# Row tables for an expert gather: two products and a quarter of the one-hot tables change engines

## The chip, the cores and the metric

The kernel runs on one core of a Trainium2 chip as one program. The metric is the device time of one execution in microseconds (us). Before the change the median of three runs is 408.29 us (407.81 to 408.53). All durations below are from one profiled execution, which took 407.57 us in all; its profiled span is 405.8 us, so 1.8 us lie outside the span.

The engines are called as the profile calls them: PE (TensorE, matrix products; PEld is its loading of weights), DVE (VectorE), ACT (ScalarE), POOL (GpSimd), SP (SyncE, which issues most transfers). A name with a q at its end (DVEq) is that engine's sequencer.

## The reference, cut to what matters

Four layers stand one behind another, each added to its input `x` (32 x 64 tokens of 128 numbers): a spectral cross-attention, a mixture of experts over all experts, a masked cross-attention, and a mixture of experts in which each token takes its two best of eight experts. The change lies in the last one:

```python
logits = einsum('nc,ec->ne', xf, router_w)      # 2048 tokens, 8 experts
probs = softmax(logits, axis=-1)
top_w, top_i = top_k(probs, 2)
top_w = top_w / sum(top_w, axis=-1, keepdims=True)
comb = einsum('nk,nke->ne', top_w, one_hot(top_i, 8))
h = gelu(einsum('nc,ech->enh', xf, w1), approximate=False)
y = einsum('enh,ehc->enc', h, w2)
out = einsum('ne,enc->nc', comb, y)
```

## The kernel before, in words

The first three layers are not touched; they end at about 257 us of the span. The last layer doesn't compute all eight experts for each token. It sorts the 4096 pairs of token and chosen expert (2 choices x 2048 tokens) by expert into at most 39 tiles of 128 places, each tile of one expert, and works tile by tile: fetch 128 rows, transpose, up, gelu, down, scatter 128 rows.

For this it needs a list that says for each place of each tile which row of `normed` (the normed tokens in HBM) belongs there. The tokens stand on 128 partitions x 16 columns, so the pairs are 128 partitions x 32 columns (`NC`). The steps, nearly all on DVE, one behind another:

- From the router's choice (`sel`) PE counts ranks; DVE turns them into `spot`, the place of each pair in the sorted order, and splits it into a tile number `spot_hi` and a place in the tile `spot_lo` (L1123 to L1130). `settle()` waits until DVE's own steps are done.
- `one_hi` (L1132): for each pair a row of 40 numbers, 1 at its tile's number and 0 elsewhere, so 32 x 40 = 1280 elements for each partition, in bf16.
- The tile product (POOL, L586): `one_hi` times the column's number, into `row_hi[:, :, 0]`, 1280 elements.
- The partition product (DVE, L1134 and L1135): `one_hi` times a number that tells the partition and the choice, into `row_hi[:, :, 1]`, two instructions of 640 elements.
- `one_lo` (L1137): for each pair a row of 128 numbers, 1 at its place in the tile; four instructions, each for 8 columns (1024 elements). Each raises `ones_ready`.
- PE multiplies `one_lo` by `row_hi`, 64 matmuls that add up in one bank: a group of 16 for each 8 columns. A group waits for its `ones_ready`; the first waits for both products too (`row_hi_ready`, twice).
- DVE copies the 39 columns of the sum (L1142), turns them into the lists `from_i` and `to_i`, and raises `index_ready` (L1152). PE meanwhile runs three matmuls that nobody reads (`keep_busy`).
- POOL issues the gathers of the tiles (L582), the first eight at once, and then one gather and one scatter (L596) for each tile.

`one_lo`, `one_hi` and `row_hi` lie in one tensor that the trace calls `shared`. In the last layer POOL issues 39 gathers and 39 scatters in one queue, in order; the tile's matmuls, ACT's copy (L602) and gelu (L762), and DVE's copies (L1158, L1171) stand between a gather and its scatter. At the end SP loads the scattered rows back, and ACT and DVE add them to `X` with the shares of the two experts.

There is no planner: each engine runs its instructions in the order in which its block of the code has them, and semaphores join the engines.

Of the kernel before, what the change touches and what calls it, by code (L numbers as in the profile page):

```python
# [10 lines left out]
ALU = mybir.AluOpType  # L11
ACT = mybir.ActivationFunctionType
AX = mybir.AxisListType

P = 128
B, S, D = 32, 64, 128
TOK = B * S
NT = TOK // P
# [15 lines left out]
TOP = 2  # L34
NC = TOP * NT
ET = (TOP * TOK + NE * (P - 1)) // P
SKIP = 2 * TOP * TOK
NX = 8
EW = ET + 1
KEEP_AT = {2: 1, 3: 1, 5: 1, 6: 1, 33: 1, 34: 1, 35: 1, 36: 1}  # L40
NW = 4
ROUND = 1.5 * 2.0 ** 23
# [32 lines left out]
def build(nc, x_t, c_t, c_T, mask, w0, b0, dft, inv, ident, dcsel, gate0, up0, upb0, down0, downb0,  # L75
# [3 lines left out]
    with ctx:  # L79
        def sb(name, shape, dt=F32):  # L80
            return ctx.enter_context(nc.sbuf_tensor(name, shape, dt))

        def sem(name):
            return ctx.enter_context(nc.semaphore(name))
# [69 lines left out]
        def hid_at(i):  # L154
# [6 lines left out]
        ord_s = sb("ord_s", [P, P])  # L161
        bef_s = sb("bef_s", [P, P])
        tile_s = sb("tile_s", [P, NC])
        nth_s = sb("nth_s", [P, TOP])
        start_s = sb("start_s", [P, NT])
        all1 = sb("all1", [P, P])
# [16 lines left out]
        spot_lo = sb("spot_lo", [P, NC])  # L183
        one_lo = shared[:, 0:NC * P // 2].bitcast(BF16).rearrange("p (n k) -> p n k", n=NC)
        one_hi = shared[:, NC * P // 2:NC * (P + EW) // 2].bitcast(BF16).rearrange("p (n k) -> p n k", n=NC)
        row_hi = shared[:, NC * (P + EW) // 2:NC * (P + 3 * EW) // 2].bitcast(BF16).rearrange(
            "p (n a k) -> p n a k", n=NC, a=2)
# [17 lines left out]
        def tiles_at(at, n, shape):  # L205
# [57 lines left out]
        ld = {n: sem("ld_" + n) for n in (  # L263
            "x0", "x1", "x2", "x3", "c0", "c1", "c2", "c3", "cT", "mask", "w0", "b0", "dft", "inv", "ident", "dcsel",
            "gate0", "up0", "upb0", "down0", "downb0", "sel3", "attn1", "gate1", "w1", "w2", "tables")}
# [1 line left out]
        ranks_ready = sem("ranks_ready")  # L267
        expert_ready = sem("expert_ready")
        one_hi_ready = sem("one_hi_ready")
        row_hi_ready = sem("row_hi_ready")  # L270
        ones_ready = sem("ones_ready")
        rows_ready = sem("rows_ready")
        index_ready = sem("index_ready")
# [210 lines left out]
        def _(pool):  # L484
# [94 lines left out]
            def fetch(i):  # L579
                if i >= NX:  # L580
# [1 line left out]
                nc.gpsimd.indirect_dma_start(ex[:, i % NX], None, normed[:, :],  # L582
                                             bass.IndirectOffsetOnAxis(ap=from_i[:, i:i + 1], axis=0)).then_inc(ex_loaded[i % NX], 16)

            pool.wait_ge(one_hi_ready, 1)
            nc.gpsimd.tensor_tensor(row_hi[:, :, 0], one_hi, tile_s[:, :].unsqueeze(2).to_broadcast([P, NC, EW]),  # L586
                                    ALU.mult).then_inc(row_hi_ready, 1)
            pool.wait_ge(normed_stored, 16 * NG)
            pool.wait_ge(index_ready, 1)
            for i in range(NX):  # L590
# [1 line left out]
            for i in range(ET):  # L592
                if i >= 1 and i + NX - 1 < ET:
# [3 lines left out]
                                             None, bounds_check=TOP * TOK - 1, oob_is_err=False).then_inc(ey_stored[i % 4], 16)  # L597

        @block.scalar
        def _(act):  # L600
            def copy(dst, src):
                return nc.scalar.activation(dst, src, ACT.Copy)  # L602
# [14 lines left out]
            def exp_logits(k, lo, hi):  # L617
                act.wait_ge(ldif_ready, k + 1)
                nc.scalar.activation(lexp[:, lo:hi, :], ldif[:, lo:hi, :], ACT.Exp).then_inc(lexp_ready, 1)

            act.wait_ge(zeros_ready, 1)
            copy(shared[0:PR, :].rearrange("p (m n) -> p m n", n=GC),
# [2 lines left out]
            for j in range(NT):  # L625
                g, t = divmod(j, GT)
                if j + 1 < NT:
                    copy_spec(j + 1)
                if j == 14:
                    exp_logits(0, 0, NT // 2)  # L630
                act.wait_ge(kv_ready, j + 1)
                if t == 0 and g >= 2:
                    act.wait_ge(qkv_ready, g - 1)
                copy(kv[:, g % 2, :, t, :], kv_b[j % 2][:, :].rearrange("p (c d) -> p c d", d=QD)).then_inc(kv_copied, 1)
                if t == GT - 1:
                    act.wait_ge(q_ready, g + 1)
                    for c in range(4):
                        last = copy(left[:, g % 2, c, :].rearrange("p (t d) -> p t d", d=QD),
                                    q_b[:, :].rearrange("p (t c d) -> p c t d", c=4, d=QD)[:, c])
                    last.then_inc(q_copied, 1)  # L640
                if j == 3:
                    act.wait_ge(w0_ready, 2)
                    act.wait_ge(ld["sel3"], 16)
                    act.wait_ge(ld["ident"], 16)
                    copy(select, sel3_s[:, 0:NE].unsqueeze(2).to_broadcast([PT * CP, NE, P])).then_inc(select_ready, 1)
                    copy(id_b[:, :], id_s[:, :]).then_inc(id_b_ready, 1)
                if 4 <= j < 8:
                    b = 8 * (j - 4)
                    copy(V2[:, b:b + 8, :, :].rearrange("p b h c -> p b (h c)"),
                         zeros[:, 0:HP * VC].unsqueeze(1).to_broadcast([P, 8, HP * VC])).then_inc(v2_zeroed, 1)  # L650
                if j == 12:
                    copy_turned(0, 0)
                    copy_turned(0, 1)
# [71 lines left out]
            for n in range(NS + 6):  # L725
                if n < NS:
                    act.wait_ge(sdif_ready, n + 1)
                    if n >= 2:
                        act.wait_ge(prbT_ready, n - 1)
                    nc.scalar.activation(prb[:, n % 2, :], sdif[:, n % 2].rearrange("p a k -> p (a k)"), ACT.Exp,  # L730
                                         scale=-SCALE).then_inc(prb_ready, 1)
# [11 lines left out]
            for g in range(NG):  # L743
                copy_turned(2, g)
            exp_logits(2, 0, NT - GT)
            exp_logits(3, NT - GT, NT)
            nc.scalar.activation(table_s[:, 1:2], table_s[:, 0:1], ACT.Gelu)

            def copy_exT(i):
                act.wait_ge(exT_ready, i + 1)  # L750
                if i >= 2:
                    act.wait_ge(eh_up, i - 1)
                copy(exT[:, i % 2], ext_b[i % 2][:, 0:P]).then_inc(exT_copied, 1)
# [9 lines left out]
            for g in range(NG):  # L763
                act.wait_ge(Y_loaded[g], 16 * TOP)
                for t in range(g * GT, (g + 1) * GT):
                    last = nc.scalar.activation(Y[:, 1, t, :], Y[:, 1, t, :], ACT.Copy, scale=share[:, NT + t:NT + t + 1])
# [4 lines left out]
        def _(dve):  # L771
            steps = [0]

            def step(ins):
                steps[0] += 1
                ins.then_inc(dve_step, 1)

            def settle():
                dve.wait_ge(dve_step, steps[0])
# [38 lines left out]
            for v in (W0[:, 1, 0:2, :], kvw[:, 0, :, 4, :], kvw[:, 0, :, 7, :], kvw[:, 1, :, 0:2, :], kvw[:, 1, :, 4, :],  # L818
                      kvw[:, 1, :, 6, :]):
                last = nc.vector.tensor_scalar(v, v, -1.0, None, ALU.mult)  # L820
# [243 lines left out]
            for b in range(2):  # L1064
                last = nc.vector.memset(o_b[b][:, 0:P], 0.0)
# [16 lines left out]
            def row(v, n):  # L1082
                return v.unsqueeze(1).to_broadcast([P, n, v.shape[1]])

            def col(v, n):
                return v.unsqueeze(2).to_broadcast([P, v.shape[1], n])

            tt, ts, stt = nc.vector.tensor_tensor, nc.vector.tensor_scalar, nc.vector.scalar_tensor_tensor
# [40 lines left out]
            step(stt(spot_lo[:, :], spot_hi[:, :], -float(P), spot[:, :], ALU.mult, ALU.add))  # L1129
            step(ts(spot_hi[:, :], spot_hi[:, :], 1.0, None, ALU.add))  # L1130
            settle()
            tt(one_hi, row(ord_s[:, 0:EW], NC), col(spot_hi[:, :], EW), ALU.is_equal).then_inc(one_hi_ready, 1)  # L1132
            dve.wait_ge(one_hi_ready, 1)
            ts(row_hi[:, 0:NT, 1], one_hi[:, 0:NT], nth_s[:, 0:1], None, ALU.mult)  # L1134
            ts(row_hi[:, NT:NC, 1], one_hi[:, NT:NC], nth_s[:, 1:2], None, ALU.mult).then_inc(row_hi_ready, 1)  # L1135
            for n in range(0, NC, 8):
                tt(one_lo[:, n:n + 8], row(ord_s[:, :], 8), col(spot_lo[:, n:n + 8], P), ALU.is_equal).then_inc(ones_ready, 1)  # L1137
            for c in range(TOP):
                step(tt(chosen[:, c], pick[:, c], comb[:, :, 0:NE], ALU.mult))
# [33 lines left out]
            for g in range(NG):  # L1173
                dve.wait_ge(Y_loaded[g], 16 * TOP)
                for t in range(g * GT, (g + 1) * GT):
                    last = stt(X[:, t, :], Y[:, 0, t, :], share[:, t:t + 1], X[:, t, :], ALU.mult, ALU.add)  # L1176
# [8 lines left out]
        def _(pe):  # L1185
            def mm(dst, lhsT, rhs, start=True, stop=True, **kw):
                return nc.tensor.matmul(dst, lhsT, rhs, start=start, stop=stop, **kw)  # L1187
# [247 lines left out]
            def keep_busy(dst, times):  # L1435
                for _ in range(times):
                    mm(dst, id_s[:, :], up0_s[:, 0:GT, :].rearrange("p e d -> p (e d)"))
# [38 lines left out]
            for n in range(NS + 6):  # L1476
                if n in KEEP_AT:
                    if n >= 2:
                        pe.wait_ge(prbT_copied, min(NS, n - 1))
                    keep_busy(prbT_b[n % 2][:, :], KEEP_AT[n])  # L1480
                if n + 2 < NS:
# [32 lines left out]
            chosen_by = sel[:, :, :].rearrange("p e t -> p (e t)")  # L1514
            mm(rank_b[:, 0:P], bef_s[:, :], chosen_by)
            mm(rank_b[:, P:2 * P], all1[:, :], chosen_by).then_inc(ranks_ready, 1)
            pe.wait_ge(row_hi_ready, 2)
            for n in range(NC):
                if n % 8 == 0:
                    pe.wait_ge(ones_ready, n // 8 + 1)  # L1520
                for a in range(2):
                    last = mm(rows_b[:, 0:ET], one_lo[:, n, :], row_hi[:, n, a, 0:ET], start=(n == 0 and a == 0),
                              stop=(n == NC - 1 and a == 1))
# [122 lines left out]
```

## Time and profile before

| what | value |
|---|---|
| median of 3 runs | 408.29 us |
| profiled execution | 407.57 us, span 405.8 us |
| POOL gathers and scatters, L582 and L596 | 39 and 39, from 288.45 us on |
| from `one_hi` (L1132) to the first gather | 276.52 to 288.45 us |

The page gives the busy share of each engine over the whole span; for a change to one stage the timeline of that stage says more. A row of the timeline has the start, the duration (of several alike: from the first's start to the last's end), engine, line, operation, and behind it in brackets how long the engine had been idle and who ended the wait. The line of nearly all matmuls is L1187, since they are issued by one helper.

### The profile page before, as it was taken

How to read it: one execution, taken by the hardware profiler on the slowest of the kernel's cores; microseconds unless marked ns; L12 is line 12 of the kernel's file. 1: busy time of each engine (PE TensorE's matmuls, PEld its weight loads, DVE VectorE, ACT ScalarE, POOL GpSimd, SP SyncE). 2: the span in 40 equal slices, each digit the busy share in tenths (PEclk: the TensorE clock that was granted, in tenths of full speed). 3: DMA queues.
4: the chain of work that ended last, by engine and by line, in shares of the span. 5: the costliest groups of instructions: out<-in, count | busy, mean ns of one | idle time of the engine just before them, and what ended most of it. 6: DMA issues, size and time to landing. Idle time of an engine off the chain costs nothing.

```text
span 405.8 us, 8114 instructions
## 1 busy us (share of the span) xinstructions
PE 331.4 (82%) x2737; PEld 241.0 (59%) x2737; DVE 232.1 (57%) x704; ACT 176.3 (43%) x350; POOL 137.6 (34%) x170
## 2 busy tenths in 40 slices
PE   1998989889999999999999998711798887888710
PEld 1656557457666676664566665611498877777710
DVE  2737699497744624377677778589433333323206
ACT  8345423532484364445777773210044333333205
POOL 4111020120644521411200002202477777777730
PEclk9999999999999999999999999655699999999965
DMA  7910000000121332567333200200011111111236
GB/s 216 374 27 2 0 0 2 1 2 0 40 78 33 102 102 77 165 203 219 92 93 91 71 2 27 78 1 0 22 53 53 49 50 50 47 51 43 53 76 240
DMA packets 27177, 29.25 MB, mean 72 GB/s; under 512 B 4961, under 2 KB 21543, under 8 KB 26754
## 3 DMA queue, kind: packets, MB, share of 16 engines
q1 hardware_dynamic: 24642, 24.08, 19.3%
q0 software_dynamic: 2496, 4.66, 4.3%
q8 instruction: 23, 0.38, 0.4%
q14 instruction: 16, 0.13, 0.1%
HBM read 21.38 MB, written 7.80 MB: 72 GB/s over the span
## 4 chain that ended last, share of the span: by engine, by line
PE 26%; DVE 10%; issue 9%; POOL 8%; DMA 5%; ACT 1%; POOLq 0%; SPq 0%; DVEq 0%; ACTq 0%
PE bank L1187 18%; POOL arena L582 6%; PE bank L1444 5%; POOL expert_out L596 2%; DMA expert_out<-arena,to_i 2%; PE bank L1462 2%; DMA arena<-normed,from_i 2%; DVE shared L1137 1%; DMA shared<-expert_out 1%; PE bank L1296 1%; DVE X L1176 1%; DVE X L1181 1%; DVE shared L1134 1%; DVE stats L788 1%; DVE CT L805 0%
## 5 line engine op out<-in xcount | busy, mean ns | idle before, releaser
L602 ACT ACTIVATE arena<-bank 128x128 f32<-128x128 f32 (+1 forms) x71 | 23.1, 352 | 86.5 <-PE bank L1531 58.3
L545 POOL TENSOR_SCALAR veps<-mv 128x4 f32<-128x4 f32 x16 | 4.0, 252 | 151.2 <-DVE mv L791 151.0
L582 POOL DMA_INDIRECT arena<-normed,from_i x39 | 38.6, 989 | 19.6 <-issue 11.0
L596 POOL DMA_INDIRECT expert_out<-arena,to_i x39 | 39.3, 1008 | 11.9 <-issue 10.4
L1187 PE MATMUL bank<-arena 128*128 128x128 f32 x312 | 41.5, 276 | 0.0
L1187 PE MATMUL bank<-w_s,arena 128*128 x312 | 41.2, 275 | 0.0
L1187 PE MATMUL bank<-W,spec 128*128 128x128 f32 (+1 forms) x128 | 38.3, 443 | 1.8 <-ACT arena L602 1.8
L1171 DVE COPY arena<-bank 128x128 f32<-128x128 f32 x39 | 11.4, 291 | 48.4 <-DMA expert_out<-arena,to_i 35.3
L1187 PEld LDWEIGHTS bank<-w_s,arena 128*128 128x128 f32 x312 | 38.0, 192 | 0.1
L1187 PEld LDWEIGHTS bank<-arena 128*128 128x128 f32 x312 | 37.8, 191 | 0.0
L1187 PE MATMUL bank<-xT,up_s 128*128 128x512 f32 x72 | 37.7, 605 | 0.0
L762 ACT ACTIVATE arena<-bank 128x512 f32<-128x512 f32 x39 | 23.3, 597 | 24.7 <-PE bank L1187 24.7
L1158 DVE COPY arena<-w_s 128x512 f32 x39 | 21.0, 538 | 19.0 <-issue 12.1
L602 ACT ACTIVATE Ct<-bank 128x128 f32<-128x128 f32 (+1 forms) x80 | 28.2, 403 | 6.7 <-PE bank L1468 4.7
L1187 PEld LDWEIGHTS bank<-down_s,w_s 128*128 128x128 f32 x192 | 24.9, 192 | 7.6 <-issue 5.5
L730 ACT ACTIVATE qkv<-spec 128x512 f32<-128x512 f32 x32 | 20.2, 632 | 18.9 <-DVE spec L1043 18.9
L1187 PEld LDWEIGHTS bank<-W,spec 128*128 128x128 f32 x128 | 19.8, 198 | 11.6 <-issue 10.8
L1187 PE MATMUL bank<-down_s,w_s 128*128 128x128 f32 x192 | 25.8, 277 | 0.4 <-DVE w_s L969 0.4
L1531 PE MATMUL bank<-id_s,arena 128*128 128x128 f32 x39 | 12.1, 311 | 15.9 <-DMA arena<-normed,from_i 15.3
L1030 DVE TENSOR_REDUCE smax<-bank 128x8 f32<-128x512 f32 x32 | 21.8, 682 | 4.5 <-PE bank L1187 4.4
L688 ACT ACTIVATE w_s<-bank,upb_s 128x512 f32<-128x512 f32 x24 | 16.5, 687 | 17.3 <-PE bank L1187 17.2
L969 DVE TENSOR_TENSOR w_s<-w_s,bank 128x512 f32<-128x512 f32 x20 | 13.4, 678 | 16.4 <-ACT w_s L688 16.4
(204 smaller groups left out, 639.8 us busy)
## 6 DMA issues: line engine op xcount, KB each, us to landing
w_s<-in_w SPq DMA_DIRECT2D x2, 1024.0 KB, 5.4
shared<-expert_out SPq DMA_DIRECT2D x8, 256.0 KB, 5.1
stack<-w_s SPq DMA_DIRECT2D x8, 192.0 KB, 2.7
shared<-stack SPq DMA_DIRECT2D x16, 96.0 KB
stack<-arena SPq DMA_DIRECT2D x8, 192.0 KB, 4.6
arena<-stack SPq DMA_DIRECT2D x16, 96.0 KB
w_s<-in_w SPq DMA_DIRECT2D x2, 768.0 KB, 8.4
X<-in_x_t SPq DMA_DIRECT2D x4, 256.0 KB, 6.9
```

Of the source, the lines that this page charges most:

```text
L582: nc.gpsimd.indirect_dma_start(ex[:, i % NX], None, normed[:, :], bass.IndirectOffsetOnAxis(ap=from_i[:, i:i + 1], axis=0)).then_inc(ex_lo ...
L596: nc.gpsimd.indirect_dma_start(expert_out[:, :], bass.IndirectOffsetOnAxis(ap=to_i[:, i:i + 1], axis=0), ey[:, i % 4], None, bounds_check= ...
L602: return nc.scalar.activation(dst, src, ACT.Copy)
L688: nc.scalar.activation(hid_at(i), up_b[i % 2][:, :], ACT.Silu, bias=upb0_s[:, e:e + 1]).then_inc(hid_ready, 1)
L730: nc.scalar.activation(prb[:, n % 2, :], sdif[:, n % 2].rearrange("p a k -> p (a k)"), ACT.Exp, scale=-SCALE).then_inc(prb_ready, 1)
L762: nc.scalar.activation(ehT[:, i % 2], eup_b[i % 2][:, :], ACT.Gelu).then_inc(eh_ready, 1)
L969: nc.vector.tensor_tensor(hid_at(i), hid_at(i), spread_b[k % 2][:, :], ALU.mult).then_inc(scaled_ready, 1)
L1030: step(nc.vector.tensor_reduce(smax[:, n % 2, :], sv, AX.X, ALU.max))
L1158: nc.vector.tensor_copy(w1_now[:, i % NW], w1_s[:, expert, :, :].rearrange("p k h -> p (k h)")).then_inc(w1_taken, 1)
L1187: return nc.tensor.matmul(dst, lhsT, rhs, start=start, stop=stop, **kw)
L1444: last = nc.tensor.transpose(prbT_b[n % 2][:, j * P:(j + 1) * P], prb[:, n % 2, j * P:(j + 1) * P], id_s[:, :])
L1531: nc.tensor.transpose(ext_b[i % 2][:, 0:P], ex[:, i % NX], id_s[:, :]).then_inc(exT_ready, 1)
```

## The change

The tile product leaves POOL and becomes a tensor_tensor on DVE. The partition product leaves DVE and becomes two activations on ACT (Copy with a scale for each partition). Of the 32 columns of `one_lo`, the first 24 stay on DVE as three instructions; the last 8 (n = 24 to 31) are computed on ACT: eight activations of 128 elements write the distance |spot_lo - ordinal| of one column each, and one of 1024 elements turns the distances d into max(0, 1 - d), which is 1 where the place is met and 0 elsewhere. The semaphore `row_hi_ready` becomes two, the last group of matmuls waits for ACT's `last_ones_ready`, and a nop on DVE tells ACT that `spot_lo` is ready.

```diff
+LO_DVE = 24
@@ POOL
-            pool.wait_ge(one_hi_ready, 1)
-            nc.gpsimd.tensor_tensor(row_hi[:, :, 0], one_hi, tile_s[:, :].unsqueeze(2).to_broadcast([P, NC, EW]),
-                                    ALU.mult).then_inc(row_hi_ready, 1)
@@ ACT
+            def distance(n):
+                nc.scalar.activation(one_lo[:, n, :], ord_s[:, :], ACT.Abs, scale=-1.0, bias=spot_lo[:, n:n + 1]).then_inc(distances, 1)
...
             nc.scalar.activation(table_s[:, 1:2], table_s[:, 0:1], ACT.Gelu)
+            act.wait_ge(ld["tables"], 16 * 5)
+            act.wait_ge(spot_lo_ready, 1)
+            for n in range(LO_DVE, LO_DVE + 4):
+                distance(n)
+            act.wait_ge(one_hi_ready, 1)
+            for c in range(TOP):
+                last = nc.scalar.activation(row_hi[:, c * NT:(c + 1) * NT, 1], one_hi[:, c * NT:(c + 1) * NT], ACT.Copy,
+                                            scale=nth_s[:, c:c + 1])
+            last.then_inc(nth_hi_ready, 1)
+            for n in range(LO_DVE + 4, NC):
+                distance(n)
+            act.wait_ge(distances, NC - LO_DVE)
+            nc.scalar.activation(one_lo[:, LO_DVE:NC], one_lo[:, LO_DVE:NC], ACT.Relu, scale=-1.0,
+                                 bias=all1[:, 0:1]).then_inc(last_ones_ready, 1)
@@ DVE
             settle()
+            nc.vector.nop().then_inc(spot_lo_ready, 1)
             tt(one_hi, row(ord_s[:, 0:EW], NC), col(spot_hi[:, :], EW), ALU.is_equal).then_inc(one_hi_ready, 1)
+            tt(one_lo[:, 0:8], row(ord_s[:, :], 8), col(spot_lo[:, 0:8], P), ALU.is_equal).then_inc(ones_ready, 1)
             dve.wait_ge(one_hi_ready, 1)
-            ts(row_hi[:, 0:NT, 1], one_hi[:, 0:NT], nth_s[:, 0:1], None, ALU.mult)
-            ts(row_hi[:, NT:NC, 1], one_hi[:, NT:NC], nth_s[:, 1:2], None, ALU.mult).then_inc(row_hi_ready, 1)
-            for n in range(0, NC, 8):
+            tt(row_hi[:, :, 0], one_hi, col(tile_s[:, :], EW), ALU.mult).then_inc(tile_hi_ready, 1)
+            for n in range(8, LO_DVE, 8):
                 tt(one_lo[:, n:n + 8], row(ord_s[:, :], 8), col(spot_lo[:, n:n + 8], P), ALU.is_equal).then_inc(ones_ready, 1)
@@ PE
-            pe.wait_ge(row_hi_ready, 2)
+            pe.wait_ge(tile_hi_ready, 1)
+            pe.wait_ge(nth_hi_ready, 1)
             for n in range(NC):
-                if n % 8 == 0:
+                if n % 8 == 0 and n < LO_DVE:
                     pe.wait_ge(ones_ready, n // 8 + 1)
+                if n == LO_DVE:
+                    pe.wait_ge(last_ones_ready, 1)
```

DVE's queue from the last step of `spot_hi` to the copy of PE's sum, before. `shared<-ord_s,spot_hi` is `one_hi`, `shared<-shared,nth_s` the partition product, `shared<-ord_s,spot_lo` are the `one_lo` tables:

```order
L1130 TENSOR_SCALAR spot_hi<-spot_hi 128x32
L1132 TENSOR_TENSOR shared<-ord_s,spot_hi 128x1280 [waits dve_step]
L1134 TENSOR_SCALAR shared<-shared,nth_s 128x16x40 [waits one_hi_ready]
L1135 TENSOR_SCALAR shared<-shared,nth_s 128x16x40
L1137 TENSOR_TENSOR shared<-ord_s,spot_lo 128x1024 x4
L1139 TENSOR_TENSOR chosen<-pick,comb 128x128 x2
L1142 COPY rows_f<-bank 128x39 [waits dve_step,rows_ready]
```

The same stretch of DVE's queue now; `shared<-shared,tile_s` is the tile product:

```order
L1149 TENSOR_SCALAR spot_hi<-spot_hi 128x32
L1152 TENSOR_TENSOR shared<-ord_s,spot_hi 128x1280 [waits dve_step]
L1153 TENSOR_TENSOR shared<-ord_s,spot_lo 128x1024
L1155 TENSOR_TENSOR shared<-shared,tile_s 128x32x40 [waits one_hi_ready]
L1157 TENSOR_TENSOR shared<-ord_s,spot_lo 128x1024 x2
L1159 TENSOR_TENSOR chosen<-pick,comb 128x128 x2
L1162 COPY rows_f<-bank 128x39 [waits dve_step,rows_ready]
```

One table has moved ahead of the products, the two instructions of the partition product are gone, the tile product has come in, and two tables instead of four are left behind it.

ACT's queue at the same place before, between the last exponentials of the router and the first copies of the expert loop (`arena<-bank`):

```order
L619 ACTIVATE lexp<-ldif 128x32 [waits ldif_ready]
L747 ACT_TABLE_LOAD
L747 ACTIVATE table_s<-table_s 128x1
L602 ACTIVATE arena<-bank 128x128 [waits exT_ready] x2
L762 ACTIVATE arena<-bank 128x512 [waits eh_up]
```

And now:

```order
L621 ACTIVATE lexp<-ldif 128x32 [waits ldif_ready]
L752 ACT_TABLE_LOAD
L752 ACTIVATE table_s<-table_s 128x1
L624 ACTIVATE shared<-ord_s,spot_lo 128x128 [waits spot_lo_ready,ld_tables]
L624 ACTIVATE shared<-ord_s,spot_lo 128x128 x3
L759 ACTIVATE shared<-shared,nth_s 128x16x40 [waits one_hi_ready]
L759 ACTIVATE shared<-shared,nth_s 128x16x40
L624 ACTIVATE shared<-ord_s,spot_lo 128x128 x4
L765 ACTIVATE shared<-shared,all 128x1024 [waits distances]
L604 ACTIVATE arena<-bank 128x128 [waits exT_ready] x2
```

Eleven activations stand between the gelu's table load and the expert loop, and no further table load stands among them.

## Rows read from the trace of the kernel before

**Rows 1.** Page: the span, and busy time of each engine.

```profile
span 405.8 us, 8114 instructions
...
PE 331.4 (82%) x2737; PEld 241.0 (59%) x2737; DVE 232.1 (57%) x704; ACT 176.3 (43%) x350; POOL 137.6 (34%) x170
```

**Rows 2.** Chain that ended last, row tables: start, duration, engine, what.

```profile
278.05 2.56 DVE shared L1134
...
285.50 0.73 PE bank L1187 x16
287.63 0.82 issue
288.45 1.24 POOL arena L582
```

**Rows 3.** Timeline of the row tables, all engines.

```profile
276.31 0.17 DVE L1130 TENSOR_SCALAR spot_hi<-spot_hi 128x32 f32<-128x32 f32 x1
276.52 1.49 DVE L1132 TENSOR_TENSOR shared<-ord_s,spot_hi 128x1280 bf16<-128x1280 f32 x1
278.05 2.56 DVE L1134 TENSOR_SCALAR shared<-shared,nth_s 128x640 bf16<-128x640 bf16 x1
278.09 2.34 POOL L586 TENSOR_TENSOR shared<-shared,tile_s 128x1280 bf16<-128x1280 bf16 x1 [21.01 <-DVE shared L1132]
280.54 0.37 DVE L1135 TENSOR_SCALAR shared<-shared,nth_s 128x640 bf16<-128x640 bf16 x1
280.83 4.62 DVE L1137 TENSOR_TENSOR shared<-ord_s,spot_lo 128x1024 bf16<-128x1024 f32 x4
...
285.50 0.60 PEld L1187 LDWEIGHTS bank<-shared 128*128 128x128 bf16 x16 [0.54 <-DVE shared L1137]
285.50 0.71 PE L1187 MATMUL bank<-shared 128*128 128x39 bf16 x16 [0.42 <-DVE shared L1137]
...
287.32 0.19 DVE L1150 TENSOR_TENSOR from_i<-from_f,second 128x39 int32<-128x39 f32 x1
```

**Rows 4.** Groups by line on POOL, busy, mean ns, idle before and releasers.

```profile
L596 POOL DMA_INDIRECT expert_out<-arena,to_i x39 | 39.3, 1008 | 11.9 <-issue 10.4 <-DVE arena L1171 1.5
L582 POOL DMA_INDIRECT arena<-normed,from_i x39 | 38.6, 989 | 19.6 <-issue 11.0 <-DVEq L1152 8.0 <-PE bank L1531 0.3
```

**Rows 5.** Timeline of ACT: gelu's table, first tile, end.

```profile
268.52 0.20 ACT L747 ACTIVATE table_s<-table_s 128x1 f32<-128x1 f32 x1
291.99 0.28 ACT L602 ACTIVATE arena<-bank 128x128 f32<-128x128 f32 x1 [23.27 <-PE bank L1531]
...
395.64 1.28 ACT L766 ACTIVATE shared<-shared,share 128x128 f32<-128x128 f32 x4 [9.93 <-DMA shared<-expert_out]
```

**Rows 6.** Groups by line and shape on ACT.

```profile
L766 ACT ACTIVATE shared<-shared,share 128x128 f32<-128x128 f32 x16 | 5.1, 389 | 10.5 <-DMA shared<-expert_out 10.4
...
L602 ACT ACTIVATE bres<-sel_s 96x1024 bf16<-96x1024 f32 x1 | 1.1, 1069 | 0.0
...
L602 ACT ACTIVATE id_b<-id_s 128x128 bf16<-128x128 f32 x1 | 0.3, 322 | 0.0
```

**Rows 7.** Groups by line and shape on DVE.

```profile
L1137 DVE TENSOR_TENSOR shared<-ord_s,spot_lo 128x1024 bf16<-128x1024 f32 x4 | 4.6, 1210 | 0.0
...
L828 DVE TENSOR_TENSOR bres<-bias,bhi 96x640 f32<-96x640 f32 x1 | 0.8, 820 | 0.0
...
L1120 DVE TENSOR_TENSOR chosen<-pick,place 128x128 f32<-128x128 f32 x2 | 0.7, 370 | 0.0
```

**Rows 8.** Windows: busy of each engine, granted clock, DMA share, GB/s.

```profile
276.50:285.50 9.00, 2.12 (x48) 1.79 (x49) 8.94 (x8) 0.00 (x0) 2.34 (x1) 0.50 0.01 2
...
292.00:294.00 2.00, 1.29 (x10) 1.12 (x11) 0.00 (x0) 0.57 (x3) 1.39 (x3) 1.00 0.13 41
```

**Rows 9.** Timeline of the first scatter and the copy that releases it.

```profile
296.08 0.29 DVE L1171 COPY arena<-bank 128x128 f32<-128x128 f32 x1 [4.67 <-PE bank L1187]
...
298.78 1.02 POOL L596 DMA_INDIRECT expert_out<-arena,to_i  x1 [0.31 <-issue]
```

More of the change, by code:

```diff
@@ L269, in build @@
         one_hi_ready = sem("one_hi_ready")
-        row_hi_ready = sem("row_hi_ready")
+        tile_hi_ready = sem("tile_hi_ready")
+        nth_hi_ready = sem("nth_hi_ready")
+        spot_lo_ready = sem("spot_lo_ready")
+        distances = sem("distances")
+        last_ones_ready = sem("last_ones_ready")
         ones_ready = sem("ones_ready")
```

## The prediction

> **What bounds the kernel now.** I read the page first. Its line of busy shares [rows 1] sets no bound for this change: DVE is busy for 57% of the span and POOL for 34%, yet each has a stretch in which it alone counts. The chain of waits names them. In it the row tables stand on DVE, then come the last 16 matmuls of PE, then POOL's first gather [rows 2]. So from 276.5 to 288.45 us DVE sets the pace, with PE's last group behind it.
>
> The timeline of that stretch [rows 3] shows what DVE does there. `one_hi` starts at 276.52. L1134, the first half of the partition product, starts at 278.05 and takes 2.56 us, while L1135, the same instruction on the same number of elements, takes 0.37. The difference is that POOL's tile product runs from 278.09 to 280.43: L1134 ends 0.18 after it. So 2.19 us of L1134 are waiting beside POOL. The four tables follow and end at 280.83 + 4.62 = 285.45; the fourth group of PE starts at 285.50 and ends at 286.21. From there to the first gather at 288.45 it takes 2.24 us, which the change doesn't touch.
>
> What happens to a gain behind 288.45 is read from POOL's groups [rows 4]. Gathers and scatters are busy for 38.6 + 39.3 = 77.9 us, and of the idle time ahead of them 11.0 + 10.4 us are POOL's own issue. Without the one wait of 8.0 us for L1152, only 1.8 us are put down to other engines. The first scatter starts at 298.78, the copy that it needs ended at 296.37 [rows 9], 2.4 us before. So POOL works without a pause from the first gather to the last scatter, and an earlier first gather should move everything behind it by as much.
>
> ACT is idle from 268.72 to 291.99 [rows 5]: work put there costs nothing until PE waits for it.
>
> **The change, part by part.** I follow DVE's queue. An instruction that waits for nothing starts 0.07 us before the one ahead of it ends: four tables of 1.21 us [rows 7] take 4.62 in all [rows 3], a step of 1.14.
>
> - The nop. In L1152's place a nop raised its signal at 287.63 [rows 2], 0.12 us after the instruction ahead of it ended (287.51) [rows 3]; without one `one_hi` started 0.04 us after L1130's end (276.48). Bounds: nothing, and 0.15. I take 0.10, so `one_hi` starts at 276.62.
> - `one_hi`: 1.49 - 0.07 = 1.42. The table moved ahead of the products: 1.14. It also covers the wait for `one_hi_ready`, which stands behind it now.
> - The tile product on DVE: no tensor_tensor on DVE from bf16 by 1280 elements stands in the trace. `one_hi` has the same count and takes 1.49 [rows 3]. L828 takes 0.82 for 640 elements, from one bf16 and one float32 input [rows 7]; from the two, an element costs (1.49 - 0.82) / 640 = 1.05 ns and the start 0.15 us. Upper bound: L1120, which reads one input in large strides, takes 0.37 for 128 elements, that is 1.7 ns each, and by it the product takes 2.4. Lower bound: two elements in a step, 0.15 + 0.67 = 0.82. I take 1.49, since inputs and output are those of L828 and `one_hi` in type, and the output's pattern is the one that L1135 wrote. Step 1.42.
> - Two more tables: 1.14 + 1.21.
>
> Sum on DVE: 1.42 + 1.14 + 1.42 + 1.14 + 1.21 = 6.33, so DVE's last table ends at 282.95 instead of 285.45. PE's third group starts 0.05 later, at 283.00. What is late next is PE: the fourth group no longer waits for a table of DVE, but stands behind the third. Sixteen weight loads take 0.60 [rows 3], so it starts at 283.60 and ends at 283.60 + 0.71 = 284.31, against 286.21. The gain is 1.90 us. Both groups are priced at a granted clock of 0.50, the lower level of 1.2 GHz, which PE has all through this stretch [rows 8] and should keep, as it idles before it as before.
>
> Cover on ACT, where everything added must be done by 283.60. The nop's signal at 276.58 and 0.08 until another engine starts (POOL's L586 behind L1132) [rows 3] give 276.66. A distance reads 128 elements from SBUF with one operand for each partition: L766 is of that form, 0.389 each [rows 6], four in 1.28 [rows 5]. Four end at 277.95, `one_hi` at 278.11, so the products start at 278.19. An element costs (1.069 - 0.322) / 896 = 0.83 ns [rows 6], so a product of 640 takes 0.389 + 512 x 0.83 = 0.82, the two 1.55 with an overlap of 0.09. They are ready at 279.74, before the tile product at 276.62 + 1.42 + 1.14 + 1.49 = 280.67. Four more distances end at 280.95, the last activation starts 0.08 later and takes 1.07 + 0.07 = 1.14 [rows 6]: 282.17. That is 1.4 us early. Behind it on ACT stands the first copy of the loop, 291.99 less the gain, so nothing waits there.
>
> POOL loses 2.34 us of work that stood in a gap; nothing was queued behind it but the gathers, which wait for DVE's list. Bounds of the gain from the tile product alone: 1.02 at 2.4 us, 2.57 at 0.82.
>
> The Trainium skill's page "ScalarE: Activation LUTs" speaks against such a move in its section "Rules for kernel authors": products and relu belong on VectorE, which is up to about three times as fast for each bf16 element. By that rule both products and all four tables would stand on DVE, at 1.42 + 2 x 0.29 + 1.42 + 3 x 1.14 + 1.21 = 8.05 us against 8.93 before, a gain of 0.9 instead of 1.9. The rule counts the engine's time, and here the 23 idle microseconds of ACT [rows 5] decide.
>
> **The rivals.**
>
> - *The tile product runs at two elements in a step.* For it speaks a bf16 input and output; against it L828, which has a bf16 input too and goes at one [rows 7]. Gain 2.57, time 405.7. The Trainium skill's "VectorE: DVE Perf Modes", section "What auto-detection actually checks", wants every tensor 16-bit for this, and `tile_s` is float32; it lowers my chance for this rival.
> - *The tile product goes at the pace of strided reads.* L1120 shows such a pace; here only a number is repeated, as in `one_hi`. Gain 1.02, time 407.3.
> - *The gain is given back in the expert loop.* POOL starts earlier, but PE, whose clock is low until about 290 us and full from 292 on [rows 8], gets to full clock no earlier, or the first tiles come late for another reason. Against it: 2.4 us of slack before the first scatter [rows 9]. Gain 0, time 408.3.
> - *ACT ends last: slower.* Place: the fourth group, which waits for ACT's last activation. No row has an absolute value, or a bf16 source on ACT. From 276.66 the chain takes 5.51 us by the rows above; from 1.26 times as much the gain shrinks, from 1.6 times as much (end at 285.45) the change is slower than before. At twice the rows' durations ACT ends at 276.66 + 11.0 = 287.7, PE at 288.4, 2.2 us later than before: 410.5. Against it: distances, products and last step have rows of the same size on the same engine, and no table load is added.
>
> **How the numbers follow.** The sum is made against the profiled execution: 407.57 - 1.90 = 405.67. That execution is 0.72 us below the median of the runs shown, 408.29; on the median's scale the forecast is 406.4 us, 0.5% less. Chances: forecast 74%, two elements 6%, strided pace 8%, given back 7%, ACT last 5%. The range from 405.4 to 407.6 holds the first three, with some 0.3 us for the spread of the runs (407.81 to 408.53) at either end. What a measurement can tell from no change is about 0.2%, or 0.8 us: forecast and the rival of 405.7 are faster by more, the strided pace is on the line and counts half. Faster 84%, within 0.2% 11%, slower 5%.
>
> **What would show it.** In the changed kernel's timeline: `one_hi` about 0.1 us later than before against L1130; no DVE instruction of the row tables above 1.5 us; the tile product near 1.49; DVE's third table ending 6.3 us after `one_hi` starts; the third and fourth groups of PE back to back, about 1.3 us for both; ACT's last activation ended over a microsecond before the fourth group; the first gather 1.9 us earlier; and POOL's stretch from the first gather to the last scatter unchanged at 77.9 + 21.4 + 1.8 = 101 us. The prediction is wrong if PE's fourth group waits for ACT, if the tile product takes over 2 us, or if POOL's stretch grows by as much as its start moves.

## The result, and the profile after

The changed kernel takes 406.97 us, the median of 16 runs (404.65 to 408.08), beside 408.27 for the kernel before (16 runs, 407.27 to 409.38). The medians are 1.3 us apart; the ratio of 0.9963 [0.9946, 0.9980] is some 1.5 us. The forecast was 406.4 us, with a range from 405.4 to 407.6. Timed again in a later session (again_c below) the ratio was 0.9937 [0.9919, 0.9954], some 2.6 us less. The profiled execution took 405.44 us, against 407.57.

The page of the changed kernel, span and busy time of each engine, answers to [rows 1]:

```profile
span 403.6 us, 8124 instructions
...
PE 328.6 (81%) x2737; PEld 239.5 (59%) x2737; DVE 229.3 (57%) x702; ACT 181.4 (45%) x361; POOL 135.1 (33%) x169
```

POOL has one instruction less, the tile product, whose 2.34 us are most of the 2.5 us that it is less busy. ACT has 11 instructions and 5.1 us more, about what was put there. The shares tell nothing of the gain; the chain of waits of the changed kernel does (start, duration, engine, what), against [rows 2]:

```profile
275.89 1.49 DVE shared L1152
277.38 1.14 DVE shared L1153
278.52 1.40 DVE shared L1155
279.92 2.28 DVE shared L1157 x2
282.25 1.26 PE bank L1207 x32
284.90 0.82 issue
285.72 1.24 POOL arena L587
```

DVE still sets the pace, and neither ACT nor POOL stands in the row tables. PE's last two groups now stand on the chain as one block of 32 matmuls behind DVE's last table. From the start of `one_hi` to the first gather it takes 285.72 - 275.89 = 9.83 us, against 288.45 - 276.52 = 11.93.

The timeline of the same stretch, all engines, answers to [rows 3]:

```profile
275.57 0.17 DVE L1149 TENSOR_SCALAR spot_hi<-spot_hi 128x32 f32<-128x32 f32 x1
...
275.89 1.49 DVE L1152 TENSOR_TENSOR shared<-ord_s,spot_hi 128x1280 bf16<-128x1280 f32 x1
275.89 1.28 ACT L624 ACTIVATE shared<-ord_s,spot_lo 128x128 bf16<-128x128 f32 x4 [7.91 <-DVEq L1151]
277.30 1.22 DVE L1153 TENSOR_TENSOR shared<-ord_s,spot_lo 128x1024 bf16<-128x1024 f32 x1
277.42 1.55 ACT L759 ACTIVATE shared<-shared,nth_s 128x640 bf16<-128x640 bf16 x2 [0.24 <-DVE shared L1152]
278.43 1.48 DVE L1155 TENSOR_TENSOR shared<-shared,tile_s 128x1280 bf16<-128x1280 bf16 x1
278.87 1.26 ACT L624 ACTIVATE shared<-ord_s,spot_lo 128x128 bf16<-128x128 f32 x4
279.83 2.35 DVE L1157 TENSOR_TENSOR shared<-ord_s,spot_lo 128x1024 bf16<-128x1024 f32 x2
...
280.16 1.15 ACT L765 ACTIVATE shared<-shared,all 128x1024 bf16<-128x1024 bf16 x1
...
282.25 1.25 PE L1207 MATMUL bank<-shared 128*128 128x39 bf16 x32 [0.42 <-DVE shared L1157]
...
283.53 0.20 DVE L1162 COPY rows_f<-bank 128x39 f32<-128x39 f32 x1 [0.94 <-PE bank L1207]
```

Read it engine by engine. DVE goes from one table to the next with no instruction longer than 1.49. ACT works beside it and ends at 280.16 + 1.15 = 281.31, 0.87 before DVE's third table (279.83 + 2.35 = 282.18), and so before the group that needs its table. The row that says what PE waited for names DVE's L1157, not ACT. A useful length for what follows is the time from the start of `one_hi` to the copy of `rows_f`, "the row tables" below: 283.53 - 275.89 = 7.64 us here, 9.73 before. In all four traces of each kernel it was the same to 0.01.

### The profile page after: what moved, and what is told of

It reads as the page before. It is cut to its first block, busy times and chain, and to the rows that moved or that the text cites. A ratio compares the mean times of both kernels' runs of the same rounds, so it can differ in the third digit from the quotient of the medians.

```text
span 403.6 us, 8124 instructions
## 1 busy us (share of the span) xinstructions
PE 328.6 (81%) x2737; PEld 239.5 (59%) x2737; DVE 229.3 (57%) x702; ACT 181.4 (45%) x361; POOL 135.1 (33%) x169
## 3 DMA queue, kind: packets, MB, share of 16 engines
q0 software_dynamic: 2496, 4.66, 4.3%
## 4 chain that ended last, share of the span: by engine, by line
PE 26%; issue 10%; DVE 9%; POOL 8%; DMA 5%; ACT 1%; POOLq 0%; SPq 0%; DVEq 0%; ACTq 0%
PE bank L1207 18%; POOL arena L587 6%; PE bank L1464 5%; POOL expert_out L598 2%; PE bank L1482 2%; DMA expert_out<-arena,to_i 2%; DMA arena<-normed,from_i 2%; DMA shared<-expert_out 1%; DVE X L1196 1%; PE bank L1316 1%; DVE stats L807 1%; DVE X L1201 1%; DVE shared L1157 1%; DVE CT L824 1%; PE bank L1488 0%
## 5 line engine op out<-in xcount | busy, mean ns | idle before, releaser
L1207 PE MATMUL bank<-W,spec 128*128 128x128 f32 (+1 forms) x128 | 37.4, 435 | 1.8 <-ACT arena L604 1.8
```

## The experiments

**How steady is the gain, and what makes the two medians differ?** The row tables explain 2.09 less 0.11 for the nop, that is 1.98 us, while the medians differ by 1.3 in the first session and 2.6 in a later one. Three theories. A: the stage always gives 2.0, and the rest is the runs' own spread, before the row tables and behind the loop. (For again_a and again_b, A was on record with another source of the rest: first tiles that are late where PE's clock comes up late.) B: the row tables themselves vary, as ACT or PE is sometimes late. C: the change makes the loads at the end later, and so loses part of the gain. Both kernels were run again unchanged, the changed one three times and the one before three times.

> The changed kernel once more, for a second trace of it. Both theories expect the row tables as in the first trace: from the start of one_hi 6.3 us to the end of DVE's third table, 1.25 us for PE's last two groups, 7.6 us to the copy of PE's sum. Theory A (the stage always gains 2.0 us, and what the median lacks is lost to PE's clock): where the clock reaches full only after 290 us, the first tiles are longer and the program is near 407.5 us; where it reaches full before the first up matmul, the program is near 405.2 us. Rival B (the loss lies in the row tables themselves): the 7.6 us vary from run to run by up to 2 us, at one and the same clock.

> The changed kernel a third time, for a third trace. Expected as in the run before: by theory A 7.6 us of row tables in every trace and a total that follows the time at which PE's clock gets full; by rival B row tables that differ by as much as the totals.

> The changed kernel a fourth time, timed beside the one before on the same chip. Theory: row tables of 7.64 us in its trace, and a program 0.2 to 0.5% faster than before. From SP's issue to the first sum at the end: by theory A (spread) anywhere from 4.6 to 5.5 us, by rival C (the change delays these loads) 5.0 to 5.5 again.

> The kernel before once more, for a second trace of it. In three traces of the changed kernel the first loads of the scattered rows took 5.0 to 5.5 us from SP's issue to the first sum, in the one trace of the kernel before 4.6. Theory A (the spread of the program's end, not the change): a second trace of the kernel before lies anywhere between 4.6 and 5.5. Rival C (the change itself delays these loads): 4.6 again. Both expect 9.7 us from the start of one_hi to the copy of PE's sum, as in the first trace.

> The kernel before a third time. Its second trace had 5.1 us from SP's issue to the first sum, the first had 4.6. Theory A (spread of the landing, the same for both kernels): it can be over 5.2 us. Rival C: it stays at 4.6 to 5.1, below all traces of kernels with activations in the row tables (5.0 to 5.5 in seven traces).

> The kernel before a fourth time, as the run before: by theory A anywhere from 4.6 to 5.5 us, by rival C 4.6 to 5.1. Row tables of 9.73 us by both.

Measured, each line from one profiled execution, in us:

| kernel | DVE starts on the selection | row tables | first gather to last scatter | end loads: issue to first sum | span |
|---|---|---|---|---|---|
| before | 270.11 | 9.73 | 101.33 | 4.58 | 405.77 |
| before_again | 270.19 | 9.73 | 100.92 | 5.08 | 405.97 |
| before_c | 270.63 | 9.73 | 101.40 | 5.17 | 406.95 |
| before_d | 270.17 | 9.73 | 101.17 | 5.16 | 406.24 |
| changed | 269.37 | 7.64 | 101.08 | 5.43 | 403.61 |
| again_a | 270.25 | 7.64 | 101.38 | 5.00 | 404.36 |
| again_b | 270.73 | 7.64 | 101.31 | 5.50 | 405.27 |
| again_c | 269.66 | 7.64 | 101.26 | 4.66 | 403.70 |

B fell: the third column doesn't move. C fell: again_c's end loads took 4.66, less than in three of the four traces of before. In these eight traces A holds: the mean spans are 406.23 and 404.24, 2.0 apart, and the single traces differ from each other by up to 1.4 us in what comes ahead of the stage and by up to 0.9 in the end loads. The late first tiles fell: in again_a the clock was full ahead of them, and the run took 406.17 us instead of about 405.2; again_b's loop was no longer either, as shown below. The table also shows how lucky the first pair of traces was: 0.74 us of its 2.16 came from a selection that started earlier, before anything that was changed, and the end loads gave 0.85 back.

The traces do not reach the slowest runs of the changed kernel. Its time goes with the mean granted clock of the run:

| mean granted clock | before, 55 runs of the later sessions | changed, 16 runs of the result |
|---|---|---|
| 0.941 and more | 407.38 (16 runs) | 405.53 (8 runs) |
| under 0.938 | 408.35 (29 runs) | 407.70 (6 runs) |

The medians are 1.85 us apart at the higher clock and 0.65 at the lower. The six runs in the last cell (407.41 to 408.08 us, clock 0.935 to 0.937) lie below the clock of every trace kept of the changed kernel (0.939 to 0.947). The sessions differ, and the changed kernel's own mean clock is raised where its clock comes up earlier, so the table compares like with like only roughly. But whether those six runs had their gain and lost it elsewhere, or gained less, no trace shows.

A place where the time ahead of the stage varies is the stretch from 256 us. The windows of before and of the changed kernel there (stretch, its length, busy time and instructions of PE, PEld, DVE, ACT, POOL, granted clock, DMA share, GB/s), and the four transposes in either timeline:

```profile
256.00:258.00 2.00, 1.62 (x9) 1.13 (x8) 1.51 (x7) 0.09 (x1) 1.09 (x1) 0.57 0.23 87
256.76 1.12 PE L1296 MATMUL bank<-id_s,CT 128*128 128x128 f32 x4 [0.25 <-DVE CT L805]
```

```profile
256.00:258.00 2.00, 0.95 (x7) 0.62 (x7) 1.51 (x7) 0.60 (x1) 0.92 (x1) 1.00 0.31 120
256.59 0.66 PE L1316 MATMUL bank<-id_s,CT 128*128 128x128 f32 x4 [0.30 <-DVE CT L824]
```

In before the clock had fallen to a mean of 0.57 there, in the changed kernel it was still 1.00, and the same four transposes took 1.12 and 0.66 us. In again_c they took 0.66 too, in the other six traces 1.11 or 1.12; the two traces with 0.66 are those in which the selection starts earliest. The code there is the same in both. What decides when the clock falls in a single execution no run here settles.

again_b also tests the rival "given back". Its windows and the first tile's matmuls, which in the changed kernel's first trace took 1.06 us at 290.10, and its POOL groups (busy, mean ns of one, idle before and releasers), which answer to [rows 4]:

```profile
290.00:294.00 4.00, 3.02 (x14) 2.87 (x15) 0.04 (x1) 1.09 (x4) 3.09 (x4) 0.67 0.16 49
...
291.50 1.93 PE L1207 MATMUL bank<-arena 128*128 128x128 f32 x8
```

```profile
L598 POOL DMA_INDIRECT expert_out<-arena,to_i x39 | 39.5, 1013 | 11.9 <-issue 10.7 <-DVE arena L1191 1.2
L587 POOL DMA_INDIRECT arena<-normed,from_i x39 | 38.3, 983 | 41.0 <-DVEq L1172 29.4 <-issue 11.0 <-DVE arena L1191 0.6
```

Here the clock fell back to the lower level when the first tiles began, and their matmuls took nearly twice as long, as that rival wanted. POOL's stretch stayed at 101.31 us all the same: its idle time is issue as before, and DVE's results made it wait for 1.2 + 0.6 us in all. The copy that the first scatter needs, and that scatter:

```profile
296.07 0.29 DVE L1191 COPY arena<-bank 128x128 f32<-128x128 f32 x1 [6.03 <-PE bank L1207]
...
297.41 1.02 POOL L598 DMA_INDIRECT expert_out<-arena,to_i  x1 [0.30 <-issue]
```

So 1.05 us were left between the two, of 2.4 in before [rows 9]: the slack bore this dip, and what a longer one would do no trace shows. (The 29.4 us behind DVE's L1172 are no new wait: with the tile product gone from POOL, its idle time has one end instead of two.)

**pool_tile: the tile product back on POOL, ACT's parts kept.** It tells apart whether only the partition product (a tensor_scalar) waits beside POOL, or whether the tables (tensor_tensor from two inputs in SBUF) and POOL hold each other up as well (Q).

```
+            pool.wait_ge(one_hi_ready, 1)
+            nc.gpsimd.tensor_tensor(row_hi[:, :, 0], one_hi, tile_s[:, :].unsqueeze(2).to_broadcast([P, NC, EW]), ...
...
-            tt(row_hi[:, :, 0], one_hi, col(tile_s[:, :], EW), ALU.mult).then_inc(tile_hi_ready, 1)
```

> Only ACT's part of the change: the tile product goes back to POOL, the partition product and the last quarter of the one-hot tables stay on ACT. Theory P (POOL's product holds up only DVE's tensor_scalar, as L1134 showed, and not DVE's tensor_tensor): POOL's product runs from about 1.6 to 3.9 us after the start of one_hi, DVE's three tables end at 4.9, PE's groups end at about 6.5 instead of 7.6: 1.1 us faster than the changed kernel. Rival Q (POOL's product and DVE's tables hold up one another too): one of DVE's tables takes over 3 us or POOL's product starts a microsecond late, DVE ends at 6 to 7.4 us, PE at 7.3 to 8.8: 0 to 1.2 us slower than the changed kernel. The page SBUF — State Buffer of the Trainium skill, section Who interferes with whom, says that a VectorE instruction with two inputs in SBUF contends with a GpSimd instruction that reads SBUF, and so speaks for Q.

Measured: 407.40 us (10 runs), ratio 0.9974 [0.9956, 0.9992]; row tables 8.38. The timeline:

```profile
278.36 1.22 DVE L1156 TENSOR_TENSOR shared<-ord_s,spot_lo 128x1024 bf16<-128x1024 f32 x1
278.52 3.25 POOL L591 TENSOR_TENSOR shared<-shared,tile_s 128x1280 bf16<-128x1280 bf16 x1 [21.13 <-DVE shared L1155]
279.49 4.49 DVE L1158 TENSOR_TENSOR shared<-ord_s,spot_lo 128x1024 bf16<-128x1024 f32 x2
```

DVE's table ends at 279.58. POOL's product begins inside it and takes 3.25 us instead of 2.34; what it has beyond that table is 281.77 - 279.58 = 2.19. The next two tables take 4.49 instead of 2.35: the second has 1.13 of it, so the first ended at about 282.85, 1.08 after POOL. Q is right: the durations add up as if the two took turns, the table waiting 3.36 - 1.21 = 2.15 us beside the 2.19 that POOL had left. The Trainium skill's "SBUF — State Buffer", section "Who interferes with whom", says that a VectorE instruction with two SBUF inputs contends with a GpSimd instruction that reads SBUF. The two durations agree. So with the partition product gone from DVE, POOL's product holds up a table instead, and taking it off POOL still makes the row tables 0.74 us shorter (8.38 to 7.64).

**dve_all: only POOL's part of the change.** Against the kernel before; DVE does all, ACT nothing.

```
-            nc.gpsimd.tensor_tensor(row_hi[:, :, 0], one_hi, ...
...
+            tt(row_hi[:, :, 0], one_hi, col(tile_s[:, :], EW), ALU.mult).then_inc(row_hi_ready, 1)
```

> Only POOL's part of the change: the tile product moves to DVE, the partition product and all four tables of one-hot numbers stay there, ACT gets nothing. Theory (the 2.56 us of L1134 were 0.37 of work and the rest waiting beside POOL): both tensor_scalars take about 0.37, the tile product 1.48, and from the start of one_hi to the copy of PE's sum it takes about 8.9 us, against 9.7 before and 7.6 after the change: 0.8 us faster than before. Rival (L1134 is slow by itself, for instance because it reads what was just written): it takes 2.5 us again and the row tables 11 us, 1.3 us slower than before.

Measured: 407.51 us (10 runs), ratio 0.9981 [0.9965, 0.9998]; row tables 8.96. The timeline of DVE:

```profile
278.12 0.39 DVE L1131 TENSOR_SCALAR shared<-shared,nth_s 128x640 bf16<-128x640 bf16 x1
278.43 0.38 DVE L1132 TENSOR_SCALAR shared<-shared,nth_s 128x640 bf16<-128x640 bf16 x1
278.72 1.48 DVE L1133 TENSOR_TENSOR shared<-shared,tile_s 128x1280 bf16<-128x1280 bf16 x1
280.12 4.62 DVE L1135 TENSOR_TENSOR shared<-ord_s,spot_lo 128x1024 bf16<-128x1024 f32 x4
```

The first half of the partition product takes 0.39 where it took 2.56: the prediction read the 2.19 us rightly as waiting. Taking POOL's work to DVE saves that and costs 1.42, a gain of 0.77. The rest is ACT's share and the order: 8.96 to 7.64, less 0.11 for the nop, is 1.2 us, of which some 0.1 is the table that moved ahead of the products and covers their wait (1.41 us from `one_hi` to the next start, here 1.52). That stands against the rule of the Trainium skill's "ScalarE: Activation LUTs", section "Rules for kernel authors", that the prediction weighed: here products and tables on DVE are about 1.1 us the slower, as ACT was idle.

**tile_wide: the tile product with 16-bit inputs throughout.** ACT writes the tile numbers beforehand as 1280 bf16 elements, into a part of `shared` that is not in use then.

```
+            copy(tile_w[:, :, :], tile_s[:, :].unsqueeze(2).to_broadcast([P, NC, EW])).then_inc(wide_ready, 1)
...
-            tt(row_hi[:, :, 0], one_hi, col(tile_s[:, :], EW), ALU.mult).then_inc(tile_hi_ready, 1)
+            dve.wait_ge(wide_ready, 1)
+            tt(row_hi[:, :, 0], one_hi, tile_w[:, :, :], ALU.mult).then_inc(tile_hi_ready, 1)
```

> The changed kernel, and the tile product's second input is written out beforehand by ACT as 1280 numbers in bf16 instead of being repeated from float32. Theory (tensor_tensor goes at two elements in a step only where all three tensors are 16-bit and run without repeats, so the forecast's 1.49 us was the price of the float32 input): the tile product falls from 1.48 to about 0.82 us, and the row tables from 7.64 to about 7.0: 0.65 us faster than the changed kernel. Rival (the pace is that of the output's rows of 40, or of any tensor_tensor): 1.48 us again and no gain. The page VectorE: DVE Perf Modes of the Trainium skill, section What auto-detection actually checks, speaks for the theory.

Measured: 405.28 us (5 runs), ratio 0.9943 [0.9924, 0.9962]; row tables 6.97. The timeline:

```profile
268.52 1.25 ACT L606 ACTIVATE shared<-tile_s 128x1280 bf16<-128x1280 f32 x1
...
279.08 0.82 DVE L1159 TENSOR_TENSOR shared<-shared 128x1280 bf16<-128x1280 bf16 x1
279.81 2.36 DVE L1161 TENSOR_TENSOR shared<-ord_s,spot_lo 128x1024 bf16<-128x1024 f32 x2
```

The product takes 0.82 instead of 1.48 us, exactly the lower bound that the prediction worked out for two elements in a step; ACT's copy lies in its idle time. So the output's rows of 40, the same in both, did not set the pace. The new input differs in two things: it is bf16 instead of float32, and it is written out instead of repeated. Which of them kept the product at one element in a step this run does not separate. The Trainium skill's "VectorE: DVE Perf Modes", section "What auto-detection actually checks", wants every tensor 16-bit with step ±1 for the doubled pace; both durations agree.

**keep14: PE kept busy ahead of the row tables.** One theory: PE's last groups run at the lower clock because PE idles before them, and matmuls that nobody reads, put into that gap, make them shorter. The rival: the clock falls again before the groups come, as the gap can't be filled up to them, and nothing is gained.

```
+            keep_busy(bank[5][:, :], 6)
             pe.wait_ge(sel_ready, 1)
...
+            keep_busy(bank[5][:, :], 8)
```

> The changed kernel with 14 more matmuls that nobody reads: six behind the last logits and eight behind the rank matmuls, in stretches in which PE waits for DVE (6.4 and 8.3 us). Theory A (the clock at half its speed costs the row tables some tenths, and its dips the first tiles): the granted clock is back at its full level before the groups of the row tables, these take 0.35 us instead of 0.7, and the row tables about 7.0 instead of 7.64; the program is 0.5 to 1 us faster than the changed kernel. Rival D (PE's clock does not matter here, since DVE sets the pace before and POOL behind): only the last two groups get shorter, at most 0.5 us, or nothing where the clock stays low. If the extra matmuls run over their stretch, the rank matmuls or the first group start late and the kernel is slower.

Measured: 405.99 us (10 runs), ratio 0.9964 [0.9940, 0.9988]; row tables 7.64, as without them. PE's timeline, and the windows (columns as above):

```profile
270.64 7.03 PE L1207 MATMUL bank<-up_s,id_s 128*128 128x512 f32 x16
279.87 0.62 PE L1207 MATMUL bank<-shared 128*128 128x39 bf16 x16 [2.20 <-DVE shared L1155]
...
282.14 1.25 PE L1207 MATMUL bank<-shared 128*128 128x39 bf16 x32 [0.42 <-DVE shared L1157]
```

```profile
267.00:280.00 13.00, 10.80 (x33) 4.75 (x32) 12.16 (x43) 5.17 (x12) 0.00 (x0) 1.00 0.00 1
281.00:287.00 6.00, 5.57 (x53) 3.39 (x54) 3.43 (x12) 0.21 (x1) 1.24 (x1) 0.50 0.00 0
```

The granted clock was full (2.4 GHz) from 267 to 280, and the rank matmuls ahead of the tables profit: from the selection to `one_hi` it takes 6.17 instead of 6.52. But PE was idle from 277.67 to 279.87, and from 281 on the clock was at the lower level again: the last two groups take 1.25 us as before. For the row tables the first theory falls and the rival stands, for this filling; one that reaches up to the groups was not tried.

**all_three and wide_no_nop: is there a better version?** all_three joins tile_wide and keep14 and drops the nop; wide_no_nop leaves the extra matmuls out. Without the nop, the instruction that writes `spot_lo` raises the signal itself:

```
-            step(stt(spot_lo[:, :], spot_hi[:, :], -float(P), spot[:, :], ALU.mult, ALU.add))
+            stt(spot_lo[:, :], spot_hi[:, :], -float(P), spot[:, :], ALU.mult, ALU.add).then_inc(spot_lo_ready, 1)
...
-            nc.vector.nop().then_inc(spot_lo_ready, 1)
...
+            dve.wait_ge(spot_lo_ready, 1)
```

> The changed kernel with the tile product's input in bf16, the 14 extra matmuls, and the nop taken away (the step that writes spot_lo signals ACT itself). Expected by the theories above: 0.65 us from the tile product, 0.5 from PE's last two groups at full clock, 0.1 from the nop, so the row tables at about 6.5 us and the program 1.2 us below the changed kernel, near 405.7 us. By the rivals 0 to 0.6 us.

> The changed kernel with the tile product's input in bf16 and without the nop, but with no further matmuls. Theory D (PE's clock in the waiting stretches is worth nothing or little): row tables of 6.97 us as with the bf16 input alone, one_hi 0.1 us earlier, and the program 0.8 us below the changed kernel. Theory A (the 14 matmuls were worth 0.5 us): the program is 0.4 us or more above the kernel with all three edits, that is above 405.7 us.

Measured: all_three 405.33 us (12 runs), ratio 0.9951 [0.9932, 0.9969], row tables 6.97; wide_no_nop 404.96 (7 runs), ratio 0.9937 [0.9913, 0.9961], row tables 6.98. In both the gap ahead of `one_hi` was 0.04 us again. The 6.5 us expected for all_three missed, as PE's last groups gained nothing. Ahead of the row tables the extra matmuls do shorten the way from the selection to `one_hi`, 5.96 us in all_three against 6.41 in wide_no_nop, but the times, taken on different chips, don't show it. By its trace wide_no_nop is shorter than the changed kernel by 0.66 in the row tables and 0.11 ahead of them, 0.77 us in all, and its median is the lowest of all kernels. By time it isn't set apart: on the same chip the changed kernel (again_c) took 405.40 us (6 runs), with the same ratio of 0.9937.

## Why the prediction was right, and where it was not

- **The nop.** `one_hi` started 0.15 us behind L1149's end, against 0.04 before: 0.11, forecast 0.10.
- **DVE's chain.** From `one_hi` to the end of the third table 282.18 - 275.89 = 6.29 us, forecast 6.33. The tile product, for which before had no row, took 1.48, forecast 1.49.
- **ACT's cover.** Distances 1.28 and 1.26 (forecast 1.28), products 1.55 (1.55), last activation 1.15 (1.14). It was done about 1.5 us before PE's fourth group began, forecast 1.4. The rival "ACT ends last" is out by that much.
- **PE's last two groups** stand back to back and take 1.25, forecast 1.31, at the lower clock as forecast.
- **The first gather.** From the end of the last instruction ahead of the nop to the first gather 9.98 us instead of 11.97: 1.99, forecast 1.90.
- **Behind it.** POOL's stretch is 101.08 us, forecast 101 and unchanged. But the premise of the rival "given back", that PE gets to full clock no earlier, was false: the clock was still 0.50 from 288 to 290 in before, and in the changed kernel full from 286 (in its three other traces it came up between 287 and 289). The windows of before, then of the changed kernel:

```profile
288.00:290.00 2.00, 2.00 (x4) 0.91 (x3) 0.85 (x2) 0.00 (x0) 1.25 (x2) 0.50 0.00 0
```

```profile
284.00:286.00 2.00, 2.00 (x4) 0.85 (x3) 0.72 (x6) 0.00 (x0) 0.28 (x1) 0.64 0.00 0
286.00:288.00 2.00, 1.19 (x3) 0.19 (x1) 1.28 (x3) 0.00 (x0) 1.70 (x2) 1.00 0.07 18
```

- **The step that failed** is the last one, from the trace to the time. The forecast carried over 0.72 us, by which the profiled execution of before lay under its median; in the changed kernel it was 406.97 - 405.44 = 1.53. And "some 0.3 us for the spread of the runs" was read from three runs, where the 16 runs of the changed kernel spread over 3.4 us, in step with their granted clock. So the medians gave 1.3 and 2.6 us where the stage gives 2.0. That the profiled time, 405.44, came so near to 405.67 was in part luck, as said above of the first pair of traces. The range holds the first median by 0.6 us; again_c's, 405.40, lies on its lower edge.

What stays open: what sets the moment at which the clock falls around 256 us; whether the changed kernel's runs at a low clock keep the whole 2.0 us, and with it why the two sessions differ in the gain; and whether wide_no_nop beats the change in time, for which more runs would be needed.

## What to carry to other kernels

Compare two instructions of the same shape in one stretch: where one takes seven times the other, look at which engine ran beside it, since work on a "free" engine can hold up the one that sets the pace. Work moved to an engine that is truly idle costs nothing up to its deadline, so work out the deadline and how far the durations would have to grow to miss it. And before a single pair of traces is taken for the size of a gain, see how much the stretches that were not touched differ between them.

## What the runs showed of the hardware

Two tensor_tensor instructions, one on DVE and one on POOL, held each other up as if they took turns: 3.36 us instead of 1.21 on DVE and 3.25 instead of 2.34 on POOL. A product of 1280 bf16 elements took 1.48 us with one float32 operand of 32 numbers, repeated, and 0.82 with that operand written out in bf16. And the granted clock, full for 13 us in keep14, was back at 0.50 from 281 us, after PE had idled from 277.67 to 279.87 and then run 16 short matmuls.
